# Pairwise bilinear products: one whole-row store per tile from tile 8 on, and three changes in the order of the work at the start and in each tile

**Profile.** The page is one execution under the profiler, slowest core; times in us unless marked ns, Lnnn a source line. Parts: engine busy times, 40 slices in busy tenths (PEclk is TensorE's granted clock), DMA queues, the critical chain, the costliest instruction groups (busy, mean ns, idle before and its releaser), DMA issues.

```text
span 246.6 us, 3909 instructions
## 1 busy us (share of the span) xinstructions
PE 212.6 (86%) x1300; PEld 170.5 (69%) x1324; DVE 167.7 (68%) x329; ACT 144.0 (58%) x238; POOL 184.9 (75%) x164
## 2 busy tenths in 40 slices
PE   7699799989898989999999989898999999999000
PEld 2577677878686868777777868686868777787000
DVE  5877976767685876768686768586776768678200
ACT  4679784756666566566574765666566566453000
POOL 7004999797997979797979798897979797857200
PEclk9679999999999999999999999999999999999655
DMA  6799998999999799999999999999999999999991
GB/s 230 257 374 371 358 345 333 407 364 415 419 413 410 326 414 397 413 396 464 395 427 420 440 418 432 414 426 416 428 426 426 426 427 408 389 453 399 456 397 65
DMA packets 15192, 96.12 MB, mean 390 GB/s; under 512 B 2117, under 2 KB 3141, under 8 KB 11589
## 3 DMA queue, kind: packets, MB, share of 16 engines
q1 hardware_dynamic: 14901, 95.57, 95.1%
q10 hardware_dynamic: 272, 0.31, 0.4%
HBM read 10.61 MB, written 85.20 MB: 389 GB/s over the span
## 4 chain that ended last, share of the span: by engine, by line
PE 52%; POOL 20%; issue 9%; ACT 8%; DMA 3%; POOLq 1%; SPq 1%; DVE 0%
PE slot L526 23%; PE slot L518 17%; POOL out_sb L279 13%; PE turned L510 10%; POOL x_parts L269 7%; ACT t_sb L351 6%; PE slot L556 2%; DMA b_sb<-in_L_rec_b_dram 2%; DMA bias_rows<-b_parts 1%; ACT W_stack L323 1%; POOLq L126 1%; SPq L217 1%; ACT x_stack L343 0%; ACT x_stack L318 0%; DVE b_parts L446 0%
## 5 line engine op out<-in xcount | busy, mean ns | idle before, releaser
L439 DVE TENSOR_TENSOR out_sb<-slot,x_sb 128x544 f32<-128x544 f32 (+18 forms) x306 | 153.2, 555 | 58.8 <-PE slot L526 55.7
L279 POOL TENSOR_TENSOR out_sb<-t_sb,x_sb 128x768 f32<-128x768 f32 (+3 forms) x94 | 119.9, 1298 | 30.7 <-ACT t_sb L351 28.3
L526 PE MATMUL slot<-W_stack,x_stack 128*128 128x512 f32 (+15 forms) x560 | 141.1, 363 | 0.0
L510 PE MATMUL turned<-ident_r,x_parts 128*128 128x128 f32 x400 | 102.5, 329 | 11.9 <-POOL x_parts L269 5.8
L518 PE MATMUL slot<-bias_rows,ones 128*128 128x512 bf16 (+1 forms) x312 | 105.3, 384 | 2.6 <-DVE out_sb L439 1.1
L526 PEld LDWEIGHTS slot<-W_stack,x_stack 128*128 128x128 f32 x560 | 97.9, 193 | 12.1
L343 ACT ACTIVATE x_stack<-turned 128x512 fp32r<-128x512 f32 (+1 forms) x112 | 60.0, 551 | 53.5 <-PE turned L510 53.4
L510 PEld LDWEIGHTS turned<-ident_r,x_parts 128*128 128x128 f32 x400 | 75.4, 196 | 20.1 <-ACT x_stack L343 17.2
L269 POOL TENSOR_TENSOR x_parts<-x_sb,x_parts 128x448 fp32r<-128x448 f32 (+2 forms) x60 | 62.8, 1058 | 13.3 <-ACT x_parts L335 13.3
L351 ACT ACTIVATE t_sb<-slot 128x1024 f32<-128x1024 f32 x47 | 48.2, 1026 | 24.0 <-PE slot L526 22.2
L518 PEld LDWEIGHTS slot<-bias_rows,ones 128*128 128x128 bf16 x336 | 31.1, 97 | 20.7 <-issue 1.4
(11 more groups left out here) (19 smaller groups left out, 10.9 us busy)
## 6 DMA issues: line engine op xcount, KB each, us to landing
out_dram<-out_sb SPq DMA_DIRECT2D x12, 2816.0 KB, 13.0
out_dram<-out_sb SPq DMA_DIRECT2D x13, 1504.0 KB, 12.8
out_dram<-out_sb SPq DMA_DIRECT2D x13, 880.0 KB, 14.5
x_sb<-in_r_x_dram SPq DMA_DIRECT2D x16, 416.0 KB, 7.9
out_dram<-out_sb SPq DMA_DIRECT2D x3, 1280.0 KB, 6.8
out_dram<-out_sb SPq DMA_DIRECT2D x3, 720.0 KB, 5.8
out_sb<-in_L_rec_W_dram SPq DMA_DIRECT2D x4, 512.0 KB, 5.8
out_dram<-out_sb SPq DMA_DIRECT2D x3, 576.0 KB, 6.8
```

Source lines behind the costliest of these rows:

```text
L279: last = nc.gpsimd.tensor_tensor(out_sb[t % 2][:, a:a + w], t_sb[n % 2][:, at:at + w], x_sb[t % RING][:, i + 1:F, :].rearrange("p f d -> p ...
L439: last = nc.vector.tensor_tensor(out_sb[t % 2][:, a:a + w], slot[use_of(t, u) % SLOTS][:, at:at + w], x_sb[t % RING][:, i + 1:F, :].rearra ...
L510: done = nc.tensor.matmul(turned[j % T_BANKS][:, at:at + P], x_parts[t % 2][:, i, :, :].rearrange("p r d -> p (r d)"), ident_r[:, :], star ...
L526: done = nc.tensor.matmul(slot[use_of(t, u) % SLOTS][:, a:z], x_stack[t % 2][:, place[i] * P:(place[i] + 1) * P], W_stack[:, unit_at[u] + ...
```

**Old kernel.**

| | us |
|---|---|
| median of three runs (lowest, highest) | 248.38 (248.22, 249.24) |
| the profiled execution's own time | 248.54 |
| its span in the profile | 246.6 |
| TensorE busy in matmuls | 212.6 |
| GpSimd busy | 184.9 |
| VectorE busy | 167.7 |
| ScalarE busy | 144.0 |

**Computes.**

```python
# x: 2048 x 26 x 32, W: 325 x 32 x 32, b: 325 x 32, all float32
i_idx, j_idx = triu_indices(26, k=1)                 # 325 pairs (i, j), i < j
t = einsum('bpd,ped->bpe', x[:, i_idx, :], W) + b    # product of field i with the matrix of its pair
y = t * x[:, j_idx, :]                               # 2048 x 325 x 32
```

**Change tried.** From tile 8 on a tile is written by one store of all its columns, issued when all of its units are multiplied, where three stores were issued as their fields were ready; the wait for a free output buffer follows from it. In each tile the third piece of the next tile's split (high on ScalarE, low on GpSimd) goes ahead of the unit that stood before it. In tile 0 the fifth piece of W is loaded ahead of the three transfers of the bias rows instead of behind them. TensorE runs sixteen matmuls on zeros at the start instead of twelve, one more between the first two groups of turns, and five before it waits for the bias rows.

```diff
--- before.py
+++ after.py
@@ -95,15 +95,17 @@
     SECOND = [(2, 7, 12), (4, 5, 7), (4, 12, 14), (5, 4, 5), (5, 14, 15), (7, 2, 4), (9, 0, 2), (9, 15, 17), (10, 17, F - 1)]
     FIRST = [(0, 8, 9), (0, 10, 11), (1, 7, 8), (1, 11, 12), (2, 9, 10), (3, 6, 7), (3, 12, 13), (5, 4, 5), (5, 14, 15),
              (4, 5, 6), (4, 13, 14), (7, 2, 4), (7, 15, 17), (9, 0, 1), (10, 18, F - 1), (8, 1, 2), (8, 17, 18)]
+
+    WHOLE, LATE = 8, [(10, 0, F - 1)]
     CHUNKS = [(4, 15), (0, 4), (15, F - 1)]
     chunk_of = {i: c for c, (lo, hi) in enumerate(CHUNKS) for i in range(lo, hi)}
 
 
     USUAL_TURNS = [3, 2, 2, 2, 2, 2, 2, 2, 2, 3, 3]
-    WARM_UP = 12
+    WARM_UP = 16
 
     def stores_of(t):
-        return FIRST if t == 0 else SECOND if t in (1, 2) else THIRD if t == 3 else STORES
+        return FIRST if t == 0 else SECOND if t in (1, 2) else THIRD if t == 3 else STORES if t < WHOLE else LATE
 
     def chunk_stores(t, c):
 
@@ -180,6 +182,11 @@
         gps_done = sem("gps_done")
         stored = [[sem(f"stored{h}_{c}") for c in range(len(CHUNKS))] for h in range(2)]
 
+        def freed(t, i):
+
+            c = chunk_of[0] if t - 2 >= WHOLE else chunk_of[i]
+            return stored[t % 2][c], 16 * chunk_stores(t, c)
+
         block = ctx.enter_context(nc.Block())
 
         def load_x(eng, t):
@@ -211,11 +218,11 @@
             load_pack(sp, 0)
             load_w(sp, 2)
             load_w(sp, 3)
+            load_w(sp, 4)
             sp.wait_ge(bias_zero, 1)
             for part, done in enumerate((1, 3, 4)):
                 sp.wait_ge(b_split, done)
                 sp.dma_start(bias_rows[part:part + 3 * GROUPS - 2:3, :], b_parts[:, part, :]).then_inc(bias_in, 16)
-            load_w(sp, 4)
             load_pack(sp, 1)
             load_x(sp, 1)
             for k in range(5, NW):
@@ -275,7 +282,7 @@
                 for i in UNITS[u][0]:
                     a, w = first_col(i), width(i)
                     if t >= 2:
-                        pool.wait_ge(stored[t % 2][chunk_of[i]], 16 * chunk_stores(t, chunk_of[i]))
+                        pool.wait_ge(*freed(t, i))
                     last = nc.gpsimd.tensor_tensor(
                         out_sb[t % 2][:, a:a + w], t_sb[n % 2][:, at:at + w],
                         x_sb[t % RING][:, i + 1:F, :].rearrange("p f d -> p (f d)"), ALU.mult)
@@ -296,8 +303,8 @@
             for t in range(1, TILES):
                 pool.wait_ge(x_in[t % RING], 16 * (t // RING + 1))
                 x_low(t + 1, 1)
+                x_low(t + 1, 2)
                 multiply(t, 1)
-                x_low(t + 1, 2)
                 x_low(t + 1, 3)
                 multiply(t, 5)
                 x_low(t + 2, 0)
@@ -388,9 +395,9 @@
             x_empty(1, 3)
             for t in range(1, TILES):
                 x_high(t + 1, 1)
+                x_high(t + 1, 2)
                 x_empty(t, 4)
                 copy(t, 1)
-                x_high(t + 1, 2)
                 x_empty(t, 5)
                 x_empty(t, 6)
                 x_high(t + 1, 3)
@@ -435,7 +442,7 @@
                 for i in UNITS[u][0]:
                     a, w = first_col(i), width(i)
                     if t >= 2:
-                        dve.wait_ge(stored[t % 2][chunk_of[i]], 16 * chunk_stores(t, chunk_of[i]))
+                        dve.wait_ge(*freed(t, i))
                     last = nc.vector.tensor_tensor(
                         out_sb[t % 2][:, a:a + w], slot[use_of(t, u) % SLOTS][:, at:at + w],
                         x_sb[t % RING][:, i + 1:F, :].rearrange("p f d -> p (f d)"), ALU.mult)
@@ -485,8 +492,13 @@
         @block.tensor
         def _(pe):
             pe.wait_ge(warm_set, 1)
-            for n in range(WARM_UP):
-                nc.tensor.matmul(slot[0][:, 0:BANK], warm[:, 0:P], warm[:, :], start=True, stop=True)
+
+            def warm_up(n):
+
+                for _ in range(n):
+                    nc.tensor.matmul(slot[0][:, 0:BANK], warm[:, 0:P], warm[:, :], start=True, stop=True)
+
+            warm_up(WARM_UP)
             pe.wait_ge(ident_set, 3)
 
             def turn(m):
@@ -583,7 +595,9 @@
                     bias(0, u, lo, hi)
 
             turns(0)
+            warm_up(1)
             turns(1)
+            warm_up(5)
             pe.wait_ge(ones_set, 3)
             pe.wait_ge(bias_in, 3 * 16)
             first(0)
```

**After the run.** The kernel now needs 2.5% more time.

| | before | changed | ratio (95% interval) |
|---|---|---|---|
| time, us (median; range) | 248.3 (247.4 to 249.2) | 254.45 (253.5 to 255.0) | 1.0247 (1.0214 to 1.028) |
| span of the profiled execution, us | 246.6 | 253.0 | |

The change made the kernel 2.5% slower. The direction was forecast; at +6.1 us instead of +3.0 us the time lies above the range.

The account below looks back on a forecast made before the run. The prediction took POOL products and DMA as almost level limits in the steady tiles, with DMA setting the end. Its terms, +4.5 + 0.5 - 1.5 - 0.5 = +3.0 us, gave 251.4 us, range 247.0 to 253.6.

Parts of the forecast that it names:

- The tail costs 4.5 us: After the last tiles: with one store per tile nothing of tile 14 leaves early, so transfers end at 245.9 us, +4.5 us.
- The buffer wait costs 0.5 us, the PSUM slots absorb the rest: Output buffers come free about 14.8 us after their tile's end, past the 13.3 us period; three PSUM slots absorb most, +0.5 us.
- The moved split removes hardly any wait: In each tile, moving the split's third piece ahead was to end hardly any wait; no term in the sum.
- 1.5 us come back in tile 0: In tile 0, zeros in the gaps and the earlier fifth piece give back 1.5 us, which PE carries through all tiles.
- Fewer, longer packets: 0.5 us: In the DMA transfers of whole-row stores: fewer, longer packets save 0.5 us.

**Why the prediction had the sign and missed the size.**

The change was forecast to cost 3.0 us, mostly through a tail behind the last tile, and cost 6.1. The sign was right, but the term that gave it its sign measured nothing, so that was luck. Luck too is the near hit for the whole-row stores alone: tail, buffer wait and fewer packets add up to +4.5 us, and 4.7 us were measured (252.8 against 248.1 us), but with nothing for the tail and all of it for the buffer wait.

**The main cause.** With one store per tile, every product of tile t waits until all 5.3 MB of tile t - 2 have landed. A whole store is issued only at its tile's end and takes 14.7 to 15.8 us to land when nothing is queued ahead of it, more than the 13.3 us of a tile, so the refill of a buffer can't begin on time. Compute and stores of one buffer then run in turn. This is shown from two sides. With the issue behind a tile's end just as late, but three stores and each product waiting for its own, the kernel took 248.53 us against 254.45. With whole rows only in the last two tiles, where nobody waits for them, the kernel before took 248.71 us (ratio 1.0003, 0.9968 to 1.0038); with whole rows from tile 8 on, and nothing else changed, it took 252.8 us.

**"The tail costs 4.5 us": wrong, and the largest term of the sum.** The step said that data of tile 14 which can no longer leave early push the end of the transfers from 241.4 to 245.9 us. With whole rows in tiles 14 and 15 alone they do make a hole in the DMA, and the last store landed at 245.8 us, so the modelled end was right (its start, 2.3 us behind the tile's end where about 2 were named, is 0.3 us of it). Wrong was the end that it was compared with: 241.4 us is where the summed rate of the 16 engines falls. In the kernel before one engine worked on past 245 us (shares of 0.08 and 0.07, about one engine of 16), and the last store landed at 246.1 us. Our reading is that the hole lets the engine that is behind catch up: afterwards nearly all end together, at 243.5 us, and the last at 245.3. The term measured nothing beyond its interval (248.71 us, ratio 1.0003).

**"The buffer wait costs 0.5 us, the PSUM slots absorb the rest": the term that was mis-sized.** The whole-row stores alone cost 2.0% of the time (252.8 us, ratio 1.0201), and with the tail at nothing that is this wait. The landing was put at 14.8 us behind the tile's end; 15.5 us were measured in most tiles of that kernel. More than that, the step treated one late buffer by itself, while the lateness comes back in every tile: landing plus refill, 15.6 + 11.8 us, is 27.4 us for two tiles where the kernel before takes 26.5. The stores of tiles 9, 11, 13 and 15 were issued at 153.2, 180.8, 208.3 and 236.7 us. The last pair is the dearest: 28.4 us instead of 24.6, as tile 15, with no next tile to prepare, took only 11.3 us before and now waits for store 13. That makes 1.1 + 1.1 + 3.8 = 6.0 us at the last issue, which indeed came 6.3 us later than before (236.7 against 230.4). That store landed 13.7 us after its issue instead of 15.7, so 4.3 us are left in the span (250.9 against 246.6). Waits of 1.0 to 2.8 us came up six times, and the slots didn't hide them.

**"The moved split removes hardly any wait": wrong, and the faster tiles lengthened the wait for the store.** Moved alone it brought a tile from 13.25 to 12.15 us, and yet 248.53 us for the kernel. The waits that it ends were small and many: TensorE's turns waited 5.8 us in all for GpSimd's part of the split, 0.4 us at most at a time, and 4.6 us for ScalarE to empty the banks, 0.3 us at most; with the piece moved 0.3 us of the first is left and nothing of the second. The gain ends in waits for buffers: from 130 us on products waited 12.8 us for stores, while the DMA share stood at 0.99 to 1.02 from 120 to 230 us. With whole stores the faster tiles lengthen the longest single wait from 2.8 to 6.5 us. TensorE's granted clock averages 0.74 in the 12 us from 153.2 us, after 5.9 us of idle time, and the refill takes 14.1 us where with whole rows alone, after a wait of 2.5 us, it took 11.8 at a clock of 1.00. The other two refills of the changed kernel, after waits of VectorE of 2.9 and 4.0 us, took 13.3 us at a mean clock of 0.87. So tile 14's store was issued at 224.7 us instead of 221.4, and tile 15's, though ready at 236.0 instead of 236.7, had to follow it and landed at 252.5 instead of 250.4 us. That is how the traces account for what the changed kernel takes more than whole rows alone (254.45 against 252.8 us), a difference that is itself not clear of noise. What part the clock has and what part the order of the work wasn't separated; with three stores to the end the granted clock averaged 0.89 from 135 to 150 us too, and the time stayed at 248.26 us. The Trainium skill, "TensorE: Matmul & The Clock Gate", section "HAM oscillation — how this bites in real kernels", describes this pattern, compute that waits for DMA and starts cold each time; the trace agrees for these three refills, with 1.55 us for three matmuls after the longest wait and 0.85 us later.

**"1.5 us come back in tile 0": wrong, what the clock gave was spent again.** The step was that more zeros and an earlier fifth piece of W make tile 0's matmuls faster and bring its work forward. The first four of the matmuls at issue (each row holds four, not four pairs as the step said) did take 1.28 us instead of 2.27, all sixteen 4.6 instead of 6.3; the first four took 1.3 us in all four traces with the changed start, and 2.27 in three of four with the old one. But the bias rows, whose transfers now stand behind the fifth piece of W, came later: TensorE's first matmul on them began at 10.5 to 11.2 us in the traces with the changed start and at 9.5 to 9.7 with the old one. The first store was issued at 14.0 to 14.7 us with the changed start and at 13.1 to 14.9 with the old one. The 13.1 is of the kernel with only the split moved, the one where those four took 1.28 us without more zeros. So 14.29 against 14.86 us, the two kernels of this case, lies within what two executions of the same start differ by, and with three stores kept to the end the kernel showed no gain (248.26 us).

**"Fewer, longer packets: 0.5 us": about right for the engines, but it never reached the time.** By the packets in the traces (medians) one of 41,600 B takes 1,538 ns in an engine, those of 22,528, 12,032 and 7,040 B together 836 + 451 + 267 = 1,554 ns. Eight rows per engine and tile make 0.13 us per tile, 1%, and 1.0 us over eight tiles. The DMA stood idle for longer than that in its holes. The Trainium skill, "DMA: Bandwidth & Descriptors", section "🎯 Rules for kernel authors", advises to coalesce small transfers into one large one; here the pieces were 0.9 to 2.9 MB, and joining them gave 1% of the transfer and took away the early release of the buffer.

**What to carry to other kernels.**

A store of a double-buffered output is also what gives the buffer back: cut it where the next user begins, so that the first columns that are needed again are the first to be free, and join stores only where nobody waits for the buffer. Compare issue to landing plus refill with two tile times before you join anything. To find the end of a DMA-bound kernel, look at the last share of one sixteenth in the trace and not at where the total rate falls. Here compute that ended 4 us earlier didn't move it.

**What the runs showed of the hardware.**

- The DMA engines ended far apart where their queues had not run empty, and close together after a hole. In the kernel before and with three stores to the end, the bulk ended at about 241 and 238 us and the last engine at 245 in both. After a hole (whole rows in tiles 14 and 15 of the kernel before) fourteen of sixteen ended within 0.4 us and the other two one packet (1.5 us) later. The Trainium skill, "DMA: Bandwidth & Descriptors", section "🔬 Why a DMA increments its semaphore by 16 and not by 1", says that the engines finish independently and that only the full count of 16 means that all data has landed; the trace agrees: with three stores to the end the last store, issued at 226.2 us, landed only after 19.6 us, at 245.8 us, nearly 8 us after the total rate had fallen. What slows the one engine was not tried.
- A 5.3 MB store takes 12.3 us by its packets (8 x 1.538 us) and 14.7 to 15.8 us from issue to landing when it is issued into a hole of the DMA: 2.4 to 3.5 us go beside the data, not the 2 us that the prediction took. Those issued 0.5 to 2.6 us before the store ahead of them had landed took 13.7 to 15.8 us.
